# The output bias of a feed-forward stage, moved from a GpSimd add into PSUM by one bf16 matmul per block

## The diff under test

The bias is split into three rows of bf16 numbers, on partitions 0, 32 and 64 of a zeroed tile `fb2rows`, in the layout step (five dependent steps on VectorE, eight instructions). For each block TensorE multiplies a tile of ones by those rows, read four times over by a broadcast, into the whole PSUM bank of the block (512 columns) before the feed-forward products, which then accumulate on it. GpSimd's add of the bias is gone, and so is VectorE's wait for it.

```diff
@@ tiles, and GpSimd's start
+        fb2part = sb("fb2part", [P, 2, D], BF16)
+        fb2rest = sb("fb2rest", [P, 2, D])
+        fb2rows = sb("fb2rows", [P, D], BF16)
...
+            pool.memset(fb2rows[:, :], 0.0)
@@ def mixer_ffn(i, u), GpSimd
-                if live(j):
-                    wait_apart(pool, consts, (ln_done[1], j + 1))
-                    pool.tensor_tensor(x_of(j), x_of(j), fb2bc[:, :].unsqueeze(1).to_broadcast([P, T, D]),
-                                       ALU.add).then_inc(f_bias, 1)
@@ TensorE
+                pe.wait_ge(rows_done, 5)
...
             def ffn_out(i, u, ts):
+                if 0 in ts:
+                    after(pe, f_x, i - 1)
+                    pe.matmul(fo_ps[u][:, :], ones_bf[:, :], fb2rows[:, :].unsqueeze(1).to_broadcast([P, T, D]),
+                              start=True, stop=False)
                 pe.wait_ge(f_gelu, HC * (i + 1))
                 for t in ts:
                     for c in range(HC):
                         last = pe.matmul(fo_ps[u][:, t * D:t * D + D], hid[u][:, c, t * P:t * P + P], bw2T[:, c, :],
-                                         start=(c == 0), stop=(c == HC - 1))
+                                         start=False, stop=(t == T - 1 and c == HC - 1))
@@ def lay_out(), VectorE
                 dve.wait_ge(consts, 3)
+                dve.tensor_copy(fb2part[:, 0, :], fb2bc[:, :]).then_inc(rows_done, 1)
+                dve.wait_ge(rows_done, 1)
+                dve.tensor_copy(fb2rows[0:1, :], fb2part[0:1, 0, :])
+                dve.tensor_tensor(fb2rest[:, 0, :], fb2bc[:, :], fb2part[:, 0, :], ALU.subtract).then_inc(rows_done, 1)
+                dve.wait_ge(rows_done, 2)
+                dve.tensor_copy(fb2part[:, 1, :], fb2rest[:, 0, :]).then_inc(rows_done, 1)
+                dve.wait_ge(rows_done, 3)
+                dve.tensor_copy(fb2rows[32:33, :], fb2part[32:33, 1, :])
+                dve.tensor_tensor(fb2rest[:, 1, :], fb2rest[:, 0, :], fb2part[:, 1, :], ALU.subtract)\
+                    .then_inc(rows_done, 1)
+                dve.wait_ge(rows_done, 4)
+                dve.tensor_copy(fb2rows[64:65, :], fb2rest[64:65, 1, :]).then_inc(rows_done, 1)
@@ def mixer_ffn(i, u), VectorE
                     dve.wait_ge(f_out, i - 3)
-                    dve.wait_ge(f_bias, i - 3)
                     dve.tensor_tensor(x_of(i - 4), x_of(i - 4), fo_ps[u][:, :].rearrange("p (t d) -> p t d", d=D),
                                       ALU.add).then_inc(f_x, 1)
```

More of the change, by code:

```diff
@@ L248, in build @@
         cast_done = sem("cast_done")
+        rows_done = sem("rows_done")
         setup_T = sem("setup_T")
@@ L285, in build @@
         f_out = sem("f_out")
-        f_bias = sem("f_bias")
         f_x = sem("f_x")
```

## What the kernel has to compute

```python
x = x + _L0_attn_ref(_layernorm(x), ...)                 # token mixer
x = x + _L0_ffn_ref(_layernorm(x), w1, b1, w2, b2)       # touched by the change
x = x + _L1_attn_ref(_layernorm(x), ...)
x = x + _L1_ffn_ref(_layernorm(x), ...)                  # mixture of experts
...
def _L0_ffn_ref(x, w1, b1, w2, b2):
    bw1 = _binarize(w1)
    h = jnp.einsum('bsd,hd->bsh', x, bw1) + b1
    h = jax.nn.gelu(h, approximate=False)
    bw2 = _binarize(w2)
    out = jnp.einsum('bsh,dh->bsd', h, bw2) + b2
    return out
```

## The kernel as it stood

| what | value |
|---|---|
| median of 3 runs | 1173.59 us (1172.19 to 1176.22) |
| the profiled execution | 1174.6 us, span of its trace 1173.0 us |
| TensorE busy over the span | 1049.6 us (89%) |
| VectorE busy | 868.0 us (74%) |
| GpSimd busy | 579.5 us (49%) |
| ScalarE busy | 558.8 us (48%) |
| mean granted TensorE clock | 0.961 of full speed |
| first stage | ends at about 206 us, with the last L1275 add |
| start of the bias add (L603) in two steps that follow each other | 104.44 and 114.92 us |
| start of the L397 on xn in the same two steps | 107.24 and 117.75 us |
| copy out of PSUM after the transposes of the second norm (ScalarE L721) in the same two steps | 105.03 and 115.51 us |
| wait of VectorE for a PSUM copy during the layout (L1210 after TensorE L915) | 0.56 us |

### Its profile

One profiled execution on the slowest core, in us unless ns is written; L12 is line 12 of the kernel. 1 busy time (PEld: TensorE's weight loads), 2 busy tenths in 40 slices (PEclk: granted clock), 3 DMA queues, 4 the chain that ended last, 5 costly groups with the idle time before them and its releaser, 6 DMA issues.

```text
span 1173.0 us, 25766 instructions
## 1 busy us (share of the span) xinstructions
PE 1049.6 (89%) x7479; PEld 906.7 (77%) x7480; DVE 868.0 (74%) x2760; ACT 558.8 (48%) x1272; POOL 579.5 (49%) x630
## 2 busy tenths in 40 slices
PE   3799999998989989619999999899999899999995
PEld 3466666565656656518999999899999899999994
DVE  5899995898889889725667677576776676766673
ACT  2577786453444434323445454354454354444442
POOL 3354444447777787762433445334344344434443
PEclk8699999999999999858999999999999999999998
DMA  5100001001111011129422323213223123222221
GB/s 154 31 1 0 0 0 54 1 25 50 48 35 55 32 50 50 53 72 232 85 28 33 81 29 80 35 25 83 28 39 74 23 46 70 29 28 32 30 31 14
DMA packets 75198, 54.69 MB, mean 47 GB/s; under 512 B 7220, under 2 KB 69896, under 8 KB 75144
## 3 DMA queue, kind: packets, MB, share of 16 engines
q0 software_dynamic: 26848, 30.03, 14.1%
q1 hardware_dynamic: 48296, 24.05, 7.9%
HBM read 26.90 MB, written 27.16 MB: 46 GB/s over the span
## 4 chain that ended last, share of the span: by engine, by line
PE 66%; DVE 9%; POOL 8%; issue 7%; DMA 5%; ACT 2%; SPq 1%; DVEq 1%; POOLq 0%; ACTq 0%
PE ps L1121 10%; PE ps L1123 10%; PE ps L1122 9%; PE ps L1032 9%; PE ps L985 3%; POOL dispatched L638 3%; PE ps L1108 2%; DMA region<-dispatched 2%; PE ps L1131 2%; PE ps L1110 2%; PE ps L1133 2%; PE ps L1132 2%; PE ps L1109 2%; DVE stats L355 2%; POOL region L469 2%
## 5 line engine op out<-in xcount | busy, mean ns | idle before, releaser
L1121 PE MATMUL ps<-g1h,wh 128*128 128x256 f32 x1072 | 316.1, 295 | 8.0 <-ACT region L856 6.3
L1123 PE MATMUL ps<-g1h,wl 128*128 128x256 f32 x1072 | 304.1, 284 | 0.0
L1122 PE MATMUL ps<-g1l,wh 128*128 128x256 f32 x1072 | 303.6, 283 | 0.0
L678 POOL DMA_INDIRECT out_dram<-region,ids_cur x134 | 211.9, 1581 | 181.7 <-DVE region L1510 156.6
L1121 PEld LDWEIGHTS ps<-g1h,wh 128*128 128x128 f32 x1072 | 204.4, 191 | 9.9 <-ACT region L856 8.6
L1122 PEld LDWEIGHTS ps<-g1l,wh 128*128 128x128 f32 x1072 | 204.7, 191 | 0.0
L1123 PEld LDWEIGHTS ps<-g1h,wl 128*128 128x128 f32 x1072 | 204.2, 191 | 0.0
L638 POOL DMA_INDIRECT dispatched<-xrow,idx x128 | 132.2, 1033 | 68.9 <-DVE idx L1362 32.9
L861 ACT ACTIVATE region<-ps,ebias 128x256 f32<-128x256 f32 x67 | 31.9, 476 | 241.4 <-PE ps L1133 241.4
L850 ACT ACTIVATE region<-ps,ebias 128x256 f32<-128x256 f32 x268 | 113.1, 476 | 68.4 <-PE ps L1110 68.2
L1032 PE MATMUL ps<-region,tri 128*128 128x512 f32 x256 | 123.2, 604 | 22.4 <-POOL region L469 21.7
(11 more groups left out here) (190 smaller groups left out, 2396.6 us busy)
## 6 DMA issues: line engine op xcount, KB each, us to landing
region<-dispatched SPq DMA_DIRECT2D x67, 132.0 KB
wraw<-in_L_ffn_W_dram POOLq DMA_DIRECT2D x8, 1024.0 KB
dispatched<-padrow SPq DMA_DIRECT2D x8, 660.0 KB, 7.5
xres<-in_L_attn_x_dram SPq DMA_DIRECT2D x16, 256.0 KB, 2.9
wraw<-in_L_ffn_W_dram POOLq DMA_DIRECT2D x16, 256.0 KB
out_dram<-xres SPq DMA_DIRECT2D x16, 256.0 KB, 2.5
out_dram<-region,ids_cur POOLq DMA_INDIRECT x134, 3.3
dispatched<-xrow,idx POOLq DMA_INDIRECT x128, 2.3
```

The lines of the kernel that those rows point to most:

```text
L678: pool.indirect_dma_start(out=out, out_offset=bass.IndirectOffsetOnAxis(ap=ids_cur[:, s:s + 1], axis=0), in_=yout[:, s, :], in_offset=None ...
L1121: pe.matmul(bank, wh[p][:, at2:at2 + P], g1h[:, k, :], start=(k == 0), stop=False)
L1122: pe.matmul(bank, wh[p][:, at2:at2 + P], g1l[:, k, :], start=False, stop=False)
L1123: last = pe.matmul(bank, wl[p][:, at2:at2 + P], g1h[:, k, :], start=False, stop=(k == EC - 1))
```

## A guess before measuring

VectorE was taken to set the first stage's 10.49 us steps, with ScalarE and TensorE limiting the gain to 9.75 us. Terms: 9.7 + 1.0 - 1.8 - 0.3 = 8.6 us gained; 1165.5 us said, range 1161.5 to 1170.

## Timing with the edit

New time over old: 0.9924, so faster.

The kernel takes 1163.95 us after the change (median of five runs, 1162.73 to 1168.02), against 1173.59 us before (median of five, 1171.68 to 1176.22). The medians differ by 9.6 us and the means of the five by 8.5 us. The ratio is 0.9924, with a 95% interval of 0.9897 to 0.995: faster by 0.76%. The profiled execution took 1168.02 us, with a span of 1166.4 us, so it is one of the longer ones; what follows compares stages inside the traces and not only the spans. Between 60 and 198 us the granted TensorE clock is 1.00 of full speed in the traces before and after and in those of all five experiments, so the clock has no part in what follows about the steps.

The account below looks back on a forecast made before the run.

Parts of the forecast that it names:

- The two ways in which the add cost VectorE: First stage: GpSimd's bias add delays the power that L397 waits for (0.22 us wait) and stretches L1241 by about 0.89 us.
- a ring over two steps: First stage: ScalarE's 9.11 us, VectorE's 9.4 us and 0.75 us of transposes limit each step to 9.65 us.
- TensorE's share: First stage: TensorE's own step is 9.55 to 9.65 us, and the bias matmul adds an estimated 0.1 to 0.3 us.
- The number of the step: First stage: a step was forecast at 9.75 us after the change, against 10.49 us before.
- The steps: First stage: a gain of 0.75 us in some 13 steps, 9.7 us together.
- The late instruction: First stage: a late L1238 on VectorE, stretched beside the add, gives back about 1 us more.
- The layout: Layout: eight small VectorE instructions with five waits, about 2 us less some of 0.56 us waiting: 1.8 us lost.
- The bias matmuls: End of the first stage: the added matmuls on TensorE cost 0.3 us.

## Afterwards

### Why the forecast held, and where steps of it were off

**The main cause.** The forecast was 1165.5 us, within 1161.5 to 1170; the kernel takes 1163.95 us, down from 1173.59. The cause is that the even steps of the first stage went from 10.49 to 9.77 us. In each, GpSimd's bias add had put off VectorE's normalisation of the next block. That normalisation started 2.98 or 3.00 us after the step's first mixer instruction, in turns, and starts 1.90 or 2.11 us after it now. With the add taken out and nothing in its place the step was the same 9.77 us, and the kernel took 1161.38 us. So the gain is that of the removal; the replacement costs a part of it.

**The two ways in which the add cost VectorE** were both named, and both are real: it stood ahead of the power that the normalisation waits for, and it held VectorE's own instructions up while it ran. With the add put behind that power, the four mixer instructions of VectorE still took 2.21 us in place of 1.14 in seven of nine steps, and in the other two the normalisation behind them took 2.7 to 2.9 us in place of 2.1; the step was 10.44 us, and the kernel 1171.15 us. With a small power of 1.71 us in the add's place, the same four instructions took 1.14 us beside it, but the real power came as late as before, and the step was 10.28 us. Each one alone keeps most of the 0.72 us of a step (0.67 and 0.51 us), since they run side by side: they don't add up, and mending the order alone brought 0.27% and not 0.76%.

That these instructions wait for one another agrees with the Trainium skill, SBUF — State Buffer, section "Who interferes with whom": a VectorE instruction with two SBUF inputs contends with a GpSimd instruction that reads SBUF. Both orders are in the traces. A power of 128 x 4 that started inside the 0.68 us of a two-input VectorE instruction took 1.39 us in place of 1.01; the late two-input instruction of VectorE that started 0.15 us after the add took 1.66 us in place of 0.69. The Trainium skill, SBUF — State Buffer, section "SBUF: two separate sides", has whichever starts first hold the shared ports for the whole instruction. By that the small power too should have held VectorE up, and it didn't: four two-input instructions took their 1.14 us in the midst of a power of 2.02 us. There page and measurement differ, and the measurement decides. Why a power lets them pass and an add doesn't, no run here shows.

**What stops the gain at 0.72 us** of the 0.9 to 1.1 us that VectorE's normalisation starts earlier was forecast as a ring over two steps: ScalarE's 9.11 us from its copy to the end of the softplus, VectorE's step, and the 0.75 us until the next copy. It is there. In the kernel after, VectorE waits 0.49 us for ScalarE in every second step, where it waited for no ScalarE in the even steps before, and the two steps that the ring spans take 9.91 and 9.60 us. One copy of ScalarE starts at 103.35 us, the softplus ends at 112.46, VectorE goes on at 112.50 and reaches its next first mixer instruction at 122.10, and the copy comes at 122.86: 19.51 us for two steps.

**The step that missed is TensorE's share.** The prediction put the ring at 9.65 us a step, and took 9.75 because it held that TensorE's step, of 9.55 to 9.65 us, would be lengthened by the bias matmul. The matmul does take 0.22 us of TensorE, as estimated, but without it nine steps took 87.94 us, and 87.95 with it: it costs nothing there. The missing 0.1 us is VectorE's own part of the ring, which is 9.60 us and not 9.4: in every second step the normalisation starts another 0.25 us late, behind the four mixer instructions. The trace names no other engine for that gap, and its cause stays open; it is there too in the run with the add behind the power (0.25 to 0.26 us), where VectorE waited for no ScalarE. The number of the step was right partly by luck, since one of its two reasons was wrong.

**The other terms.** The steps gave 0.46 + 6.46 + 1.65 = 8.6 us and not 9.7, since 0.75 us a step was counted for 13 steps and only nine are even; the one behind the layout gives nothing. The late instruction that the add had stretched from 0.69 to 1.66 us gave back 0.97 us, as forecast (1 us). The layout costs 1.73 us, as forecast (1.8), though for another reason than the sum had. There are seven new instructions with four waits, not eight with five; they are shorter than the 0.28 us that were counted for each, and none of VectorE's 0.56 us of waiting in the layout hides them, because what it waits for is itself behind them. The bias matmuls cost 0.07 us at the stage's end, where 0.3 was counted, but 0.5 us in the whole stage (197.5 us to the last add without them, 198.0 with them), as 0.4 us of it lies around the even steps. The terms of the forecast add up to 8.6 us and so to 1165.0 us; 1165.5 was said.

**What stays open.** The measured stretches make 7.75 us at the end of the first stage, where 8.6 us were forecast. The medians differ by 9.6 us, the means by 8.5 us, with an interval of about 6 to 12 us. What lies behind the first stage is the same program in every kernel, and in seven profiled executions (of the kernels before and after and of the five experiments) it took from 964.1 to 972.4 us, with no order that follows the change: 967.3 before, 968.4 after, 972.4 without the bias matmul, 964.1 with the add taken out. So the traces show 7.75 us as the effect, and the 1.9 us between it and the medians is within what that part scatters by. Whether any of it belongs to the change wasn't settled, and that the median came within 1.6 us of the forecast says little of the sum. A single execution here says nothing about a few microseconds: the one without the matmul took 1171.47 us, and the stage it is about ended 0.5 us earlier.

### What to carry to other kernels

A large add on GpSimd beside VectorE was paid twice here: it delayed what stood behind it in GpSimd's program, and it held up VectorE's instructions while it ran. Put elsewhere in GpSimd's program, it held up the same instructions or the next ones. Look for the same VectorE instruction with two durations in one trace (here 1.14 and 2.03 us for four), and see what GpSimd does beside the longer one. A gain on the engine that sets a loop's step can then be cut off by the next ring, which can span two steps: add up the other engines' chains before you count it, and count only the steps that are even (here nine of the 13 that were counted).

### What the runs showed of the hardware

- A GpSimd add of 128 x 512 took 1.27 us when it started on a free VectorE and 1.64 us when it started inside a two-input VectorE instruction of 128 x 512.
- The normalisation of a block on VectorE (four instructions of 128 x 128, with one SBUF tensor and two columns of scalars as inputs) took 1.11 us with no add of GpSimd beside it, 1.9 to 2.2 us beside one add of 1.27 us, and 2.7 to 2.9 us beside two.
- GpSimd's power took 1.01 us for 128 x 4; 128 x 6 and 128 x 8 took 1.71 and 2.02 us, each started about 0.15 us into a VectorE instruction of 0.68 us, a start that made the power of 128 x 4 take 1.39 us. The steps between (0.32 and 0.31 us for two columns) are even once like is compared with like; the 128 x 6 had been expected at 1.5 us because a free start was compared with a held one.
- A bf16 matmul of 128 x 512 between fp32 matmuls took 0.22 us to the start of the next, with its operand read four times over.
